# Deformable convolution: 72 gathers tap by tap in place of 56 gathers and four dense taps

## The chip, the cores and the metric

The program runs on the 8 cores of one Trainium2 chip. Each core computes one image of the batch; the cores exchange nothing. The metric is the device time of the slowest core in microseconds (us).

## The reference, cut to what matters

Four blocks follow one another on an image of 128 channels and 32 x 32 pixels: linear attention with two 3x3 convolutions, a position attention with softmax, a small bidirectional scan on the pooled image, and a bottleneck around a deformable convolution. The change lies in the last block and, with small matmuls, in the waits of the third.

```python
def _dcn(h, woff, boff, w2, b2):              # h: 32 channels
    off = conv3x3(h, woff) + boff             # 27 channels: 9 taps x (y, x), and 9 masks
    mask = sigmoid(off[:, 18:])
    y = o[:, :, 0] + base_y                   # base: the tap's place in a 3x3 window
    x = o[:, :, 1] + base_x
    samp = _bilinear(h, y, x) * mask          # 4 neighbours; a neighbour outside counts 0
    return einsum('bckhw,ock->bohw', samp, w2) + b2

h = relu(bn(conv1x1(x, w1)));  h = _dcn(h, ...)
h = relu(bn(h));               h = bn(conv1x1(h, w3));   return relu(h + x)
```

## The kernel before

Everything is written out by hand: each engine has its own instruction list, and semaphores tie them. The names below are those of the code.

**The third block's chain.** After the softmax block PE, DVE, ACT and POOL work on tiny steps in turn: group statistics (`gn_ps`, L530 and L532), the two input products (L534, L535), the first half of the product with w1 on the unchanged image (L538), the products for the scan (L540, L541), the output product (L543), and the second half of the product with w1 on the block's result (L548). Between them PE waits for DVE and ACT.

**The table.** The product with w1 is written by ACT and DVE into `S4`, four shifted copies of the 32 channels with a border of zeros (34 x 34 positions). So a column of `S4` holds the four neighbours of one sample. PE transposes `S4` in 11 tiles of 102 columns (L575), ACT and DVE copy them to `quads`, and one DMA from SP's queue (L265) writes `quad_table` to DRAM: 1,122 rows of 512 bytes, in 102 partitions.

**The index chain.** PE makes the offsets (`offsets`, L556) and turns them to 128 pixels by 27 (`offset_columns`, L564). DVE computes for each half of the image, in a row of small instructions (L1202 to L1231), the clamped position, its floor, the row of the table (`ix`) and the four weights of a sample (`wq`).

**The gathers.** POOL waits for the table and for `ix` and then issues one indirect DMA for each tap and tile of 128 pixels (L320): 128 rows of 512 bytes, the row of each partition by its own index. The image has 8 tiles. For tiles 0 to 3 all 9 taps are gathered, for tiles 4 to 7 the first 5: 4 x 9 + 4 x 5 = 56 gathers. A tile's gathers share a semaphore. DVE (`summed`) multiplies the rows of a tile with their weights (L1250) and adds the four neighbours (L1252, L1256), PE transposes the result (`turned`, L653) and multiplies with w2 (`convolved`, L667) and w3 (`projected`, L675), ACT and DVE finish the tile (`normed`, `finish`, `ended`).

**The dense taps.** For the second half of the image the last 4 taps are computed without a gather: ACT makes hat functions of the column and row positions (L868 to L886) from products that pick a tap's offsets (`pick_of`, L585), PE spreads the rows (`spread_rows`, L620), DVE multiplies (`samp`, L1279), and PE sums with w2 (`sampled`, L640). Per tap that is 8 steps of PE and DVE; the tiles that have been gathered are worked on in between. The sum `dsum` is then added to tiles 4 to 7 (L662). The result leaves in three DMAs of 256, 192 and 64 KB.

Of the kernel before, what the change touches and what calls it, by code (L numbers as in the profile page):

```python
# [5 lines left out]
F32 = mybir.dt.float32  # L6
F32R = mybir.dt.float32r
U32 = mybir.dt.uint32
ALU = mybir.AluOpType
# [5 lines left out]
N = H * W  # L15
# [10 lines left out]
QT = 11  # L26
QP = (H + 1) * QS // QT
INNER = 64

FEW = 5  # L30
DENSE = TAPS - FEW
EARLY = DENSE - 1
OFFS = 2 * TAPS + TAPS
GRID = 64
# [3 lines left out]
ROUND = float(2 ** 23)  # L38
# [5 lines left out]
        ("w1T", C), ("woff", 4 * 32), ("w2T", 3 * CB), ("w3T", C), ("base", T * 18),  # L44
        ("grid", HALF), ("pick", 3 * DENSE + 1), ("cell", 2), ("sum4", CB),
        ("c1b", 1), ("c2b", 1), ("gnw", 1), ("gnb", 1), ("bd", 1), ("bv", 1), ("boff", 1),
# [15 lines left out]
def build(nc, x, first, rest, convs, table, out):  # L62
    with ExitStack() as ctx:
# [56 lines left out]
        f1, h3 = Yf[96:128, 0], Yf[96:128, 1]  # L120
# [45 lines left out]
        gg = wt0  # L166
# [5 lines left out]
        G = sb("G", [128, T, 9, 128])  # L172
        sm = sb("sm", [128, 2, 9 * CB])
        sT = sb("sT", [128, 2, 3, 128])


        def halves(image):
            flat = image.rearrange("p a b -> p (a b)")
            return [flat[:, 0:HALF], flat[:, HALF:N]]

        offs, pick = xs[0:GRID + 3, 0, 0:HALF], xs[0:GRID + 3, 1, 0:3 * DENSE + 1]
        colhat, mask = halves(x3[:]), [U[:, 0:HALF], U[:, HALF:N]]
        dsum = colhat[1]
        late = work[:, QT * 128:]
        colw = [wa[:, 0:HALF], late[:, 0:HALF]]
        w2h = late[:, HALF:HALF + T * DENSE * CB].rearrange("p (t n) -> p t n", t=T)
        kvf = kvt[:].rearrange("p t c -> p (t c)")
        samp = [kvf[:, i * HALF:(i + 1) * HALF] for i in range(4)] + [E[:, 2, :], E[:, 3, :]] + halves(x2[:])
        rowhat, rowhi = E[0:2 * H, 0:2, :], f3[0:2 * H, :].rearrange("p (b n) -> p b n", b=2)
        spread = f2[0:2 * H, :]  # L190
        off4 = U
        hc = x1[0:CB].rearrange("p a b -> p (a b)")


        Gf = G[:].rearrange("p t k c -> p (t k c)")
# [5 lines left out]
        for n in ("x_in wa_in wt_in c_in zeroed wh wl xh xl kvt_ps kvt_sb ksq krn kn q_ps qh ql qsq qss_ps norm "  # L201
# [4 lines left out]
                  "tab_ps quads_a quads_v table_in off4_ps off4 hc off_ps offs w2h_ps w2h pick_ps spread_in "  # L206
                  "pick2_ps colabs colhat mask colw rowabs rowhat rowhi rowlo row_ps samp dense_ps dsum offT_ps "
                  "offT ixs wt1 em wq ix corner gw sm tr_ps sT sTlast dcn_ps h3 w3_ps o ob stored").split():
            S[n] = ctx.enter_context(nc.semaphore("s_" + n))
        gathered = [ctx.enter_context(nc.semaphore(f"s_gathered{t}")) for t in range(T)]  # L210
# [25 lines left out]
        SPREAD = (6, 7, 1)  # L236

        def tile_parts(t):

            return [(a, min(3, taps_of(t) - 3 * a) * CB) for a in range(-(-taps_of(t) // 3))]  # L240

        def tile_bank(t, step):

            if t < EARLY:
                return bank(2)[:, 3 * 128:] if step == 1 else bank(2)
            return bank(((4, 5, 6), (0, 2, 7))[(t - EARLY) % 2][step])

        def users_before(t):

            return t if t < EARLY else max(EARLY, t - 1)  # L250

        def taps_of(t):

            return TAPS if t < HT else FEW

# [3 lines left out]
        def _(sp):  # L259
# [6 lines left out]
            for part, (a, b) in enumerate(((0, 4), (4, 7), (7, 8))):  # L266
                sp.wait_ge(S["ob"], b)
                sp.dma_start(out[:, 128 * a:128 * b], res[:, 128 * a:128 * b]).then_inc(S["stored"], 16)
            sp.wait_ge(S["stored"], 16 * 3)

        @block.gpsimd
        def _(pool):
# [27 lines left out]
            for part in range(2):  # L300
                r = slice(H * part, H * part + H)
                pool.wait_ge(S["zeroed"], 14)
                if part == 1:
                    pool.wait_ge(S["spread_in"], 1)
# [1125 lines left out]
```

## Time and profile before

| | |
|---|---|
| runs of the kernel | 285.14, 285.99, 286.29 us; median 285.99 |
| the profiled execution | span 285.7 us on its slowest core, core 5 (the cores: 274.8 to 285.7) |
| PE, DVE, ACT, POOL busy | 61%, 42%, 28%, 23% of the span |
| gathers | 56, from 149.2 to 216.4 us (their issues, core 5) |
| DMA queue of the gathers | 38.3% of 16 engines over the span |

The span is the time from the first to the last instruction of the core, so it can be set beside the runs: it lies 0.3 us below their median. Times in rows count from the span's start on that row's core. A row of the timeline reads: start, duration, engine, line, operation, output<-input, shapes, count, and in brackets the idle time of the engine ahead of it with what ended it. PEclk is the granted TensorE clock: 0.50 is 1.2 GHz and 1.00 is 2.4 GHz, and values between are mixtures over the stretch.

### The profile page before, as it was taken

Reading aid. Unit: us, or ns where it says so; the run is one execution under the profiler, and the core shown is the slowest. Engines: PE = TensorE matmul, PEld = TensorE weight load, DVE = VectorE, ACT = ScalarE, POOL = GpSimd, SP = SyncE. Lnnn points to the kernel's source line nnn. Section 1 sums busy time; section 2 is a strip of 40 time slices with the busy share of each in tenths; the row PEclk is TensorE's granted clock in tenths of the full one; section 3 lists DMA queues with packets and bytes.
Section 4 is the critical chain, followed back from the end, with each engine's and each line's share of the span. In section 5 each row is a group of like instructions: output and inputs, shape, how many; then the busy total and the mean of one; then the engine's idle time right before and its main releaser. Section 6 shows DMA issues by size and latency. Waiting matters only on the chain.

```text
span 285.7 us, 1999 instructions; the slowest of 8 cores (274.8 to 285.7 us)
## 1 busy us (share of the span) xinstructions
PE 173.6 (61%) x667; PEld 97.7 (34%) x667; DVE 120.3 (42%) x249; ACT 80.9 (28%) x166; POOL 67.1 (23%) x82
## 2 busy tenths in 40 slices
PE   0599699999798983626678860102212259880555
PEld 0587477765262543312445220001000113330212
DVE  0564903238873035666587414000021067970340
ACT  2463401045545413313635400000220006130132
POOL 9000000000000014003017778777773000000000
PEclk9999999999958677655795555555555555986555
DMA  6900000000000000000027989989989898989621
GB/s 163 289 27 2 1 0 0 3 0 0 0 0 2 0 0 0 0 0 0 0 84 29 30 32 34 31 28 33 33 29 35 21 32 29 28 25 29 28 52 37
DMA packets 4082, 8.31 MB, mean 29 GB/s; under 512 B 1030, under 2 KB 2408, under 8 KB 3944
## 3 DMA queue, kind: packets, MB, share of 16 engines
q0 software_dynamic: 1792, 3.67, 38.3%
q1 hardware_dynamic: 1848, 2.21, 2.7%
q10 hardware_dynamic: 432, 2.30, 2.7%
q8 instruction: 5, 0.08, 0.1%
q14 instruction: 5, 0.04, 0.0%
HBM read 7.09 MB, written 1.10 MB: 29 GB/s over the span
## 4 chain that ended last, share of the span: by engine, by line
PE 48%; DVE 16%; issue 15%; another core or an unknown queue 10%; ACT 7%; DMA 3%; DVEq 0%; ACTq 0%
PE psum L402 9%; PE psum L620 4%; PE psum L640 3%; PE psum L429 3%; DMA wa<-in_first 3%; PE psum L330 2%; PE psum L481 2%; PE psum L473 2%; PE psum L440 2%; DVE kvt L1279 2%; PE psum L336 2%; PE psum L452 2%; PE psum L653 2%; PE psum L667 1%
## 5 line engine op out<-in xcount | busy, mean ns | idle before, releaser
L320 POOL DMA_INDIRECT G<-quad_table,ix x56 | 53.3, 951 | 28.7 <-issue 14.8
L620 PE MATMUL psum<-f 64*128 64x512 f32 x32 | 19.5, 675 | 51.1 <-issue 38.9
L620 PEld LDWEIGHTS psum<-f 64*128 64x128 f32 x32 | 8.2, 269 | 70.1 <-issue 55.0
L402 PE MATMUL psum<-attn,c 128*128 128x512 f32 x108 | 26.8, 409 | 3.1 <-ACT c L757 2.7
L293 POOL TENSOR_TENSOR work<-x 128x256 f32<-128x256 f32 x2 | 1.4, 718 | 102.3 <-DVE x L1104 102.3
L402 PEld LDWEIGHTS psum<-attn,c 128*128 128x128 f32 x108 | 20.3, 190 | 9.0 <-issue 3.4
L1250 DVE TENSOR_TENSOR G<-G,wq 128x1152 f32<-128x1152 f32 (+1 forms) x8 | 8.7, 1085 | 19.3 <-DMA G<-quad_table,ix 19.3
L868 ACT ACTIVATE x<-psum,wt 128x512 f32<-128x512 f32 x4 | 2.7, 687 | 49.3 <-remote 40.6
L1279 DVE TENSOR_TENSOR kvt<-psum,work 128x512 f32<-128x512 f32 x8 | 5.3, 684 | 20.2 <-issue 18.7
L667 PE MATMUL psum<-sT,wt 96*32 96x128 f32 (+1 forms) x40 | 8.7, 353 | 7.1 <-issue 7.0
L653 PE MATMUL psum<-wt,sm 128*96 128x128 f32 (+1 forms) x20 | 5.6, 396 | 11.2 <-DVE sm L1256 11.2
L330 PE MATMUL psum<-wkvq,xs 128*128 128x256 f32 x24 | 4.4, 362 | 10.2 <-DVE xs L950 10.2
L1071 DVE TENSOR_REDUCE mx<-psum 128x1 f32<-128x1024 f32 x8 | 9.5, 1220 | 2.6 <-PE psum L452 2.6
L1279 DVE TENSOR_TENSOR x<-psum,work 128x512 f32<-128x512 f32 x4 | 2.7, 687 | 15.7 <-remote 14.8
L429 PE MATMUL psum<-x1p,wf 128*96 128x512 f32 x36 | 9.1, 411 | 0.0
L903 ACT ACTIVATE Y<-psum,bnb,bns 32x128 f32<-32x128 f32 x8 | 3.6, 448 | 19.0 <-PE psum L667 11.9
L473 PE MATMUL psum<-f 96*128 96x512 f32 x16 | 8.0, 572 | 1.1 <-ACT E L797 1.1
L1279 DVE TENSOR_TENSOR E<-psum,work 128x512 f32<-128x512 f32 x4 | 2.7, 685 | 13.9 <-remote 11.7
L667 PEld LDWEIGHTS psum<-sT,wt 96*32 96x32 f32 (+1 forms) x40 | 4.4, 133 | 11.3 <-issue 10.1
L452 PE MATMUL psum<-f 96*128 96x512 f32 x16 | 7.2, 552 | 1.7 <-DVE mx L1071 1.7
L640 PE MATMUL psum<-kvt,work 128*32 128x512 f32 x32 | 7.7, 1062 | 0.0
L330 PEld LDWEIGHTS psum<-wkvq,xs 128*128 128x128 f32 x24 | 4.3, 273 | 10.1 <-DVE wkvq L950 10.1
(254 smaller groups left out, 341.3 us busy)
## 6 DMA issues: line engine op xcount, KB each, us to landing
wt<-in_rest ACTq DMA_DIRECT2D x1, 1287.0 KB, 13.9
G<-quad_table,ix POOLq DMA_INDIRECT x56, 54.8
G<-in_convs SPq DMA_DIRECT2D x1, 576.0 KB, 12.9
G<-in_convs ACTq DMA_DIRECT2D x1, 576.0 KB, 14.8
quad_table<-work SPq DMA_DIRECT2D x1, 561.0 KB
xin<-in_x SPq DMA_DIRECT2D x1, 512.0 KB, 7.0
wa<-in_first ACTq DMA_DIRECT2D x1, 385.0 KB, 7.5
out_x<-res SPq DMA_DIRECT2D x1, 256.0 KB, 3.4
```

Source lines behind the costliest of these rows:

```text
L320: pool.indirect_dma_start(G[:, t, k, :], None, table, bass.IndirectOffsetOnAxis(ap=ix[:, TAPS * t + k:TAPS * t + k + 1], axis=0)).then_inc ...
L330: m = mm(out, lhsT(i), rhs(j), start=start and n == 0, stop=stop and n == 2)
L402: m = mm(bank(banks[h]), cw[:, i, tap * C:(tap + 1) * C], attn[:, j, dy + HR * h:dy + HR * h + HR, dx:dx + W], start=n == 0, stop=n == 26)
L429: m = mm(bank(3 * h + n)[0:96, :], wf[:, i, dx].rearrange("p y r -> p (y r)"), x1p[:, part, image_rows(h), c0:c0 + W], start=dx == 0 and p ...
L452: m = mm(bank(b + h), f2[:, 128 * t:128 * (t + 1)], half_of(f3, h), start=True, stop=True)
L473: mm(softmax_bank(9 * g + 1 + j), f3[:, 128 * j:128 * (j + 1)], half_of(f2, g), start=True, stop=True)\
L620: mm(bank(SPREAD[u % 3]), spread[:, 128 * j:128 * (j + 1)], rowhi[:, d % 2], start=True, stop=True).then_inc(S["row_ps"], 1)
L640: m = mm(bank(3)[32 * g:32 * g + 32, :], w2h[:, j, d * CB:(d + 1) * CB], samp[j], start=d == 0 and half == 0, stop=d == DENSE - 1 and half ...
L653: m = nc.tensor.transpose(tile_bank(t, 0)[0:n, a * 128:(a + 1) * 128], sm[:, t % 2, 3 * CB * a:3 * CB * a + n], w("ident"))
L667: m = mm(tile_bank(t, 1)[0:CB, 0:128], w("w2T")[0:n, a * CB:(a + 1) * CB], sT[0:n, t % 2, a, :], start=a == 0 and t < HT, stop=a == len(pa ...
L1071: v.tensor_reduce(mx[:, t:t + 1], bank(b, 2), AX_X, ALU.max).then_inc(S["mx"], 1)
L1279: v.tensor_tensor(samp[j], bank(SPREAD[u % 3]), colw[d % 2], ALU.mult).then_inc(S["samp"], 1)
```

## The change

- **No dense taps.** `pick`, `grid`, the hat functions, `spread_rows`, `samp`, `sampled`, `dsum` and what prepares them are taken out of PE, ACT, DVE and POOL.
- **All 9 taps of all 8 tiles are gathered**, 72 gathers, tap by tap and not tile by tile. The list `parts` holds for each tap two parts of four tiles; the last tap has parts of four, two and two. Each part has its semaphore.
- **Samples outside.** DVE compares the clamped position with the unclamped one (`gg`, `vv`). Where they differ, the sample's weights become zero and its index becomes `own`, row 8p of the table for partition p, in place of the clamped position's row.
- **The table in 128-row blocks.** `QT`, `QP` go from 11 x 102 to 9 x 128: nine transposes, 1,152 rows, written from 128 partitions.
- **After the gathers** DVE handles a part in four instructions: weights, two sums, and a transpose by 32 x 32 blocks. PE then multiplies each tap, all 8 tiles at once, with a block-diagonal `w2d` into one bank; at the end one ReLU, four products with w3, four sums, four ReLUs and two DMAs of 256 KB, one from SP and one from ACT. POOL builds `w2d`.
- **Filler matmuls.** `running(b, n)` puts n matmuls of 512 columns, whose result nobody reads, ahead of six of PE's waits.

```diff
-QT = 11
-QP = (H + 1) * QS // QT
+QT = 9
+QP = 128
...
+        parts = [(k, a, b) for k in range(TAPS) for a, b in (((0, 4), (4, 8)) if k < TAPS - 1 else ((0, 4), (4, 6), (6, 8)))]
...
             pool.wait_ge(S["table_in"], 16)
-            for t in range(T):
-                if t % HT == 0:
-                    pool.wait_ge(S["ix"], t // HT + 1)
-                for k in range(taps_of(t)):
-                    pool.indirect_dma_start(G[:, t, k, :], None, table, bass.IndirectOffsetOnAxis(
-                        ap=ix[:, TAPS * t + k:TAPS * t + k + 1], axis=0)).then_inc(gathered[t], 16)
+            for n, (k, a, b) in enumerate(parts):
+                if k == 0:
+                    pool.wait_ge(S["ix"], a // HT + 1)
+                for t in range(a, b):
+                    pool.indirect_dma_start(G[:, k, t, :], None, table, bass.IndirectOffsetOnAxis(
+                        ap=ix[:, TAPS * t + k:TAPS * t + k + 1], axis=0)).then_inc(gathered[n], 16)
...
+            def running(b, n):
+                for _ in range(n):
+                    mm(bank(b), identr[:], half_of(xs[:, 0, :], 0), start=True, stop=True)
+            running(5, 8)
             pe.wait_ge(S["stat"], 1)
...
+            running(3, 8)
             pe.wait_ge(S["s4a"], 5)
             pe.wait_ge(S["s4v"], 3)
             offsets(0)
...
-            picked(0)
-            picked_masks(0)
-            picked_rows(0)
...
+            for k in range(TAPS):
+                pe.wait_ge(S["flip"], 2 * k + 2 + (k == TAPS - 1))
+                mm(bank(2)[:, 0:T * CB], w2d[:, k, :], flipped[k], start=k == 0, stop=k == TAPS - 1).then_inc(S["conv_ps"], 1)
+            pe.wait_ge(S["h3"], 1)
+            for a in range(4):
+                r = slice(32 * a, 32 * a + 32)
+                mm(bank(4 + a)[:, 0:T * CB], w("w3T")[r, :], h3[r, :], start=True, stop=True).then_inc(S["w3_ps"], 1)
...
-                v.tensor_scalar(uu[:, ts], uu[:, ts], 0.0, float(H + 1), ALU.max, ALU.min).then_inc(S["ixs"], 1)
+                v.tensor_scalar(uc[:, ts], uu[:, ts], 0.0, float(H + 1), ALU.max, ALU.min).then_inc(S["ixs"], 1)
...
+                v.tensor_tensor(gg[:, ts], uc[:, ts], uu[:, ts], ALU.is_equal).then_inc(S["ixs"], 1)
...
+                v.tensor_tensor(vv[:, ts], gg[:, ts, 0:18:2], gg[:, ts, 1:18:2], ALU.mult).then_inc(S["ixs"], 1)
...
+                v.scalar_tensor_tensor(ixf[:, ts], ixf[:, ts], vec("own"), vv[:, ts], ALU.subtract, ALU.mult).then_inc(S["ixs"], 1)
...
+                v.tensor_scalar(ix[:, HT * 9 * h:HT * 9 * (h + 1)], ixf[:, ts].rearrange("p a b -> p (a b)"), vec("own"), None,
+                                ALU.add).then_inc(S["ix"], 1)
...
+                v.tensor_tensor(em[:, ts], em[:, ts], vv[:, ts], ALU.mult).then_inc(S["wq"], 1)
...
+            for n, (k, a, b) in enumerate(parts):
+                dve.wait_ge(S["corner"], 4 * (a // HT) + 4)
+                dve.wait_ge(gathered[n], 16 * (b - a))
+                Gk = G[:, k, a:b]
+                four = Gk.rearrange("p t (g c) -> p t g c", g=4)
+                v.tensor_tensor(four, four, wq[:, a:b, k, :].unsqueeze(3).to_broadcast([128, b - a, 4, CB]), ALU.mult).then_inc(S["gw"], 1)
+                v.tensor_tensor(Gk[:, :, 0:64], Gk[:, :, 0:64], Gk[:, :, 64:128], ALU.add).then_inc(S["gw"], 1)
+                part = sm[:, n % 2, CB * a:CB * b]
+                v.tensor_tensor(part.rearrange("p (t c) -> p t c", c=CB), Gk[:, :, 0:32], Gk[:, :, 32:64], ALU.add).then_inc(S["sm"], 1)
+                v.transpose(flipped[k][:, CB * a:CB * b], part).then_inc(S["flip"], 1)
...
+    r["own"] = (8.0 * np.arange(128))[:, None]
```

PE's list in the third block before, from the group statistics to the offsets (`mv`, `gs` statistics, `work` the pooled image and the scan, `x` the image, `S` the four shifted copies, `wt` weights):

```order
L530 MATMUL psum<-mv,mean 128x1
L532 MATMUL psum<-gs,mean 128x1
L534 MATMUL psum<-work,wt 128x256
L535 MATMUL psum<-work,wt 128x256
L538 MATMUL psum<-x,wt 128x512 x2
L540 MATMUL psum<-work,wt 128x256
L541 MATMUL psum<-work,wt 128x256
L543 MATMUL psum<-work,wt 128x256
L548 MATMUL psum<-x,wt 128x512 x2
L556 MATMUL psum<-S,wt 32x512 x4
L575 MATMUL psum<-wt,S 102x128 x11
```

The same stretch of PE's list in the changed kernel, where L494 is the filler:

```order
L494 MATMUL psum<-xs,identr 128x512 x8
L499 MATMUL psum<-mv,mean 128x1
L501 MATMUL psum<-gs,mean 128x1
L494 MATMUL psum<-xs,identr 128x512 x4
L505 MATMUL psum<-work,wt 128x256
L506 MATMUL psum<-work,wt 128x256
L509 MATMUL psum<-x,wt 128x512 x2
L494 MATMUL psum<-xs,identr 128x512 x8
L512 MATMUL psum<-work,wt 128x256
L513 MATMUL psum<-work,wt 128x256
L494 MATMUL psum<-xs,identr 128x512 x10
L516 MATMUL psum<-work,wt 128x256
```

The order of the work is the same, with fillers between; two more groups of 8 stand around the product L522 (L548 before), and nine transposes of 128 columns follow in place of eleven of 102.

DVE's list before, behind the index chain's last instruction, at the first dense taps and the first gathered tile (`kvt`, `E`, `x` hold samples of the dense taps, `G` the gathered rows, `wq` their weights, `sm` the sums):

```order
L1231 TENSOR_TENSOR wq<-ay,wt 128x36 x4
L1265 TENSOR_TENSOR wa<-x,xin 128x512
L950 TENSOR_TENSOR f<-E,f 32x512
L1279 TENSOR_TENSOR kvt<-psum,wa 128x512 x4
L1279 TENSOR_TENSOR E<-psum,wa 128x512 x2
L1265 TENSOR_TENSOR work<-x,xin 128x512
L950 TENSOR_TENSOR f<-E,f 32x512
L1279 TENSOR_TENSOR x<-psum,wa 128x512 x2
L1279 TENSOR_TENSOR kvt<-psum,work 128x512
L1250 TENSOR_TENSOR G<-G,wq 128x1152
L1252 TENSOR_TENSOR G<-G 128x9x64
L1256 TENSOR_TENSOR sm<-G 128x288
```

DVE's list at the same place in the changed kernel (`kvt` and `E` now hold the sums and their transposes):

```order
L1005 TENSOR_TENSOR wq<-ay,wt 128x36 x4
L1013 TENSOR_TENSOR G<-G,wq 128x512
L1015 TENSOR_TENSOR G<-G 128x4x64
L1018 TENSOR_TENSOR kvt<-G 128x128
L1020 STREAM_TRANSPOSE E<-kvt 128x128
L1013 TENSOR_TENSOR G<-G,wq 128x512
L1015 TENSOR_TENSOR G<-G 128x4x64
```

The dense taps' instructions are gone, and the four instructions of a part repeat, 19 times in all.

## Rows read from the trace of the kernel before

**Rows 1.** The page: the span in 40 equal slices of 7.14 us (tenths busy).

```profile
POOL 9000000000000014003017778777773000000000
PEclk9999999999958677655795555555555555986555
DMA  6900000000000000000027989989989898989621
```

**Rows 2.** The page: the gathers' DMA queue: packets, MB, share of 16 engines.

```profile
q0 software_dynamic: 1792, 3.67, 38.3%
```

**Rows 3.** Line L320, core 5: duration ns min/median/max, first and last start us.

```profile
L320 POOL DMA_INDIRECT G<-quad_table,ix x56: 940/944/1118, 149.2 to 216.4; - x56
```

**Rows 4.** Timeline of DVE, core 1: the last two gathered tiles.

```profile
271.80 0.83 DVE L1250 TENSOR_TENSOR G<-G,wq 128x640 f32<-128x640 f32 x1 [5.17 <-DMA G<-quad_table,ix]
274.21 0.82 DVE L1250 TENSOR_TENSOR G<-G,wq 128x640 f32<-128x640 f32 x1 [0.43 <-DMA G<-quad_table,ix]
```

**Rows 5.** The gathers' queue on core 1: 250 to 256 us, then 272 to 274.

```profile
q0 software_dynamic: 87, 0.18, 96.9%
...
q0 software_dynamic: 34, 0.06, 17.6%
```

**Rows 6.** Timeline of POOL, core 7: the first gather.

```profile
154.15 1.12 POOL L320 DMA_INDIRECT G<-quad_table,ix  x1 [13.97 <-DMA quad_table<-work]
```

**Rows 7.** The page: matmuls of 512 columns in the first block's convolutions.

```profile
L402 PE MATMUL psum<-attn,c 128*128 128x512 f32 x108 | 26.8, 409 | 3.1 <-ACT c L757 2.7
```

**Rows 8.** Timeline of PE: three of the six waits (core 5), then core 0.

```profile
123.12 1.22 PE L540 MATMUL psum<-work,wt 128*128 128x256 f32 x2 [3.03 <-DVE work L1139]
...
128.64 1.22 PE L543 MATMUL psum<-work,wt 128*128 128x256 f32 x2 [3.45 <-DVE work L1156]
...
132.39 3.81 PE L548 MATMUL psum<-x,wt 128*128 128x512 f32 x4 [2.53 <-DVE x L1171]
...
123.25 0.70 PE L540 MATMUL psum<-work,wt 128*128 128x256 f32 x2 [2.13 <-DVE work L1139]
```

**Rows 9.** Stretches of 2 us, core 5: busy by engine, PEclk, DMA share, GB/s.

```profile
106.00:108.00 2.00, 2.00 (x7) 1.33 (x6) 0.00 (x0) 0.73 (x2) 0.24 (x1) 0.50 0.00 0
...
110.00:112.00 2.00, 0.35 (x2) 0.30 (x2) 1.39 (x5) 0.00 (x0) 1.47 (x3) 1.00 0.00 0
...
126.00:128.00 2.00, 0.00 (x0) 0.00 (x0) 1.91 (x4) 0.00 (x0) 0.00 (x0) 0.50 0.00 0
```

**Rows 10.** Timeline, core 5: the table's transposes, and the issue of its write.

```profile
139.72 2.59 PE L575 MATMUL psum<-wt,S 128*102 128x128 f32 x11
...
142.87 0.34 SPq L265 DMA_DIRECT2D quad_table<-work  x1
```

**Rows 11.** DMA on core 5, 142 to 150 us: 40 slices of 0.2 us, queue.

```profile
DMA  0000000003333343444444444444444510030000
...
q1 hardware_dynamic: 1128, 0.57, 24.3%
```

**Rows 12.** Timeline of core 0: a gather beside the first tile's weights.

```profile
170.58 1.36 DVE L1250 TENSOR_TENSOR G<-G,wq 128x1152 f32<-128x1152 f32 x1 [7.78 <-DMA G<-quad_table,ix]
170.98 1.78 POOL L320 DMA_INDIRECT G<-quad_table,ix  x1 [0.30 <-issue]
```

**Rows 13.** DVE's groups by form, core 5, 130 to 286 us: busy us, mean ns.

```profile
L1250 DVE TENSOR_TENSOR G<-G,wq 128x1152 f32<-128x1152 f32 x4 | 5.4, 1350 | 7.4 <-DMA G<-quad_table,ix 7.4
...
L1250 DVE TENSOR_TENSOR G<-G,wq 128x640 f32<-128x640 f32 x4 | 3.3, 820 | 11.9 <-DMA G<-quad_table,ix 11.9
...
L1252 DVE TENSOR_TENSOR G<-G 128x320 f32<-128x320 f32 x4 | 2.0, 492 | 0.1
...
L1256 DVE TENSOR_TENSOR sm<-G 128x160 f32<-128x160 f32 x4 | 1.3, 324 | 0.1
```

**Rows 14.** DMA issues, core 5: KB each, us from issue to landing.

```profile
out_x<-res SPq DMA_DIRECT2D x1, 192.0 KB, 1.9
out_x<-res SPq DMA_DIRECT2D x1, 64.0 KB, 1.6
```

More of the change, by code:

```diff
@@ L171, in build @@
         wq = sb("wq", [128, T, 9, 4])
[L172 to L186, printed above, removed]
-        kvf = kvt[:].rearrange("p t c -> p (t c)")
[L188 to L195, printed above, removed]
+        G = sb("G", [128, TAPS, T, 128])
+        w2d = sb("w2d", [128, TAPS, 128])
+        off4 = U
+        kvf = kvt[:].rearrange("p t c -> p (t c)")
+        flipped = [E[:, k // 2, (k % 2) * 256:(k % 2) * 256 + 256] for k in range(T)] + [kvf[:, 0:256]]
+        h3 = kvf[:, 256:512]
+        sm = kvf[:, 512:1024].rearrange("p (b n) -> p b n", b=2)
+        Gf = G[:].rearrange("p k t c -> p (k t c)")
         cstage = [Gf[:, n * 9 * C:(n + 1) * 9 * C] for n in range(2)]
@@ L234, in build, with res_rows @@
         ACT_SHIFTS = (2, 3)
[L236 to L254, printed above, removed]
+        def res_rows(a):
+            return res[:].rearrange("p (t a o) -> p a t o", t=T, a=4)[:, a]
         block = ctx.enter_context(nc.Block())
@@ L566, in offset_columns @@
                 m.then_inc(S["offT_ps"], 1)
+            running(3, 8)
             pe.wait_ge(S["s4a"], 5)
@@ L912, in _ @@
-            rows(0)
-            for n in range(3):
-                act.wait_ge(S["w2h_ps"], n + 1)
-                part = slice(3 * n, min(3 * n + 3, T))
-                cols = (part.stop - part.start) * DENSE * CB
-                a_(w2h[:, part, :].rearrange("p t c -> p (t c)"), bank((2, 3, 6)[n])[:, 0:cols], ACT.Copy).then_inc(S["w2h"], 1)
-            for d in range(DENSE):
-                if d < DENSE - 1:
-                    columns(d + 1)
-                    rows(d + 1)
-                if d >= 2:
-                    ended(d - 2)
-                if d >= 1:
-                    turned(d - 1)
-                    normed(d - 1)
@@ L942, in _ @@
-            ended(T - 1)
+            act.wait_ge(S["conv_ps"], TAPS)
+            a_(h3, bank(2)[:, 0:T * CB], ACT.Relu, scale=bns[:, 1:2], bias=bnb[:, 1:2]).then_inc(S["h3"], 1)
+            for a in range(4):
+                act.wait_ge(S["o"], a + 1)
+                a_(res_rows(a), res_rows(a), ACT.Relu, bias=bnb[:, 2:3]).then_inc(S["ob"], 1)
+            act.wait_ge(S["ob"], 4)
+            act.dma_start(half_of(out, 1), half_of(res, 1)).then_inc(S["stored"], 16)
         @block.vector
```

323 lines of the change are left out of this document (42 added, 281 removed).

## The prediction

> **What bounds the kernel now.** I read the forty slices first [rows 1]. Up to about 142 us PE is nearly always busy; from there to 270 us one line alone is full, DMA, while POOL stops early and PE is mostly idle at the lower clock of 1.2 GHz (PEclk 5). The stage of the deformable convolution, about half of the span, is therefore held by the gathers' queue, and not by the dense taps that PE, ACT and DVE compute beside it. The queue table says the same [rows 2]: 38.3% of 285.7 us is 109.4 us of all 16 engines for 56 gathers, 1.95 us per gather. POOL issues one in 1.21 us (0.94 and an idle of 0.27): its 56 start between 149.2 and 216.4 us [rows 3], yet DVE on core 1 still waits for the products of the last two tiles until 271.8 and 274.2 us [rows 4].
>
> Why is a gather so slow? On core 1, between 250 and 256 us, 0.18 MB keep the engines busy for 96.9%: 44 packets of 4 KB (eight rows of 512 bytes each), 93 us of engine time, 2.1 us each. Between 272 and 274 us the queue moves 0.06 MB for 17.6%, 15 packets in 5.6 us, 0.4 us each. Both are 30 GB/s [rows 5]. The same total comes through whether many engines ask or few, so the limit lies in what they read and not in the cost of a row on an engine. What they read can be counted from the reference's inputs: 99.8% of the sample positions lie outside the image, and the clamp of before sends 91% of a core's 7,168 reads to the four corner rows of the table, 36 to 48% of them to one row. In after, a sample that leaves the image reads row 8p of its own partition p, with its weight set to zero: 128 different rows in nearly every gather.
>
> **Head: the first gather.** In after the work behind the first gather is alike on all cores, so the core that starts gathering last should end last. That was core 7, at 154.15 us, against 149.2 on core 5 [rows 3, 6]; before, core 5 still ended last, by its queue. I sum from 154.15.
>
> Fillers: 46 matmuls of 512 columns. A stream of such matmuls takes 0.25 us each at full clock (26.8 us for 108) [rows 7], so about 0.5 at half. PE waits there 2.6, 1.7, 3.0, 3.5, 2.5 and 2.5 us (three of the six in [rows 8]); groups of 8, 4, 8, 10, 8 and 8 need 2.0, 1.0, 2.0, 2.5, 2.0 and 2.0 us at full clock and fit, but twice that at half clock and don't: PE runs in order, and each late group holds the matmul behind it by 0.4 to 1.5 us. The clock rows [rows 9] show that PE was fully busy from 106 to 108 us at 0.50 and had 1.00 from 110 to 112, and that 126 to 128, with PE idle, was at 0.50. The first fillers follow right on the last busy stretch, so most groups should find full clock. Gain: the 256-column product took 1.22 us on core 5 and 0.70 on core 0, where the clock was up [rows 8], 0.5 for each of three on the chain; of the 3.81 us at L548 the first half product saves 0.9, and the second then waits for DVE. That is 2.4 at best. I take 1.9, with the ends at a gain of 3 and a loss of 2.
>
> Table: 9 transposes in place of 11 (2.59 us, 0.24 each [rows 10]) save 0.5 at half clock, 1.2 with some of it at full clock; ACT's last copy has 128 columns, not 384. I take 0.8 (0.4 to 1.3). The write of the table goes from 142.87 to the first gather's 149.2 [rows 3, 10], 6.4 us, and POOL waits for it (as on core 7 in [rows 6]). In it the DMA line stands at 4 tenths, as if six or seven of 16 engines worked; 24.3% of 8 us is 31 us for 1,122 rows, 0.028 us each, so 187 rows on each of six make 5.2 us and leave 1.2 fixed [rows 11]. With 128 partitions I take all 16: 72 rows, 2.0 us, and the 1.2: a gain of 3.2 (2 to 3.8). The Trainium skill, "DMA: Bandwidth & Descriptors", section "Why a DMA increments its semaphore by 16 and not by 1", says that a transfer uses the largest count up to 16 that divides its slowest dimension, which for 102 is 6 and for 128 is 16; the 4 tenths agree. DVE's index chain has as many instructions as before and starts with the transposes' end, so it is done about when the table is. The removed copies and grids had idle engines around them: nothing. The new memset and copies on POOL lie in its idle time ahead of the sums: nothing. First gather: 154.15 - 1.9 - 0.8 - 3.2 = 148.25 us.
>
> **Gathers.** 72 starts 1.214 us apart: 71 x 1.214 + 0.94 = 87.1 us to the end of the last issue; some cores step by 1.247, which makes 89.5. DVE costs something on top. On core 0 a gather that starts inside L1250 (170.58 to 171.94) takes 1.78 us and not 0.94: it ends 0.82 after L1250 does [rows 12], as do the other two there that start in it. So a DVE instruction with two inputs in SBUF holds the gather that starts under it until it ends. In after each part of four tiles brings a product of 512 elements (0.69 us, on the line through 1,350 ns for 1,152 and 820 for 640 [rows 13]) and two sums (0.43 and 0.29, by the same rows), 1.4 us in every 4.9; one start should fall into it and wait about half of the product, 0.3 us. 18 parts end before the last issue: 5.4 us, bounds 0 and 0.6 each (10.8). The Trainium skill, "SBUF — State Buffer", section "Who interferes with whom", says that a DVE instruction with two SBUF inputs contends with a GpSimd instruction that reads SBUF; its lock by whole instructions agrees with these rows. Sum: 92.5. The dense taps go and give nothing by themselves: they hid behind the queue. What they covered, if the queue opens, is nothing that comes later: POOL's issues and the tail do not wait for them.
>
> **Tail**, from the end of the last issue: landing 1.0 (the 64 KB store, of a gather's size, lands 1.6 after its issue [rows 14], less what the issue covers); the last part on DVE with two tiles 0.43 + 0.29 + 0.23, and a transpose that the trace doesn't have, between a 32-column copy's 0.2 and a 64-column one's 0.3: 1.3 with hops; the last tap's product 1.3 to ACT (L540's 1.22 and a hop), relu 0.5, four products with w3T 1.3 if side by side, 3.6 if one after another; DVE adds 4 x 0.5, partly under them, ACT 0.5; the store of 512 KB on two queues 2.8 (192 KB took 1.9), the end 0.3. 11.4 us, from 10.3 to 12.5.
>
> **Sum.** 148.25 + 92.5 + 11.4 = 252.2 us of span. The span before, 285.7, stands 0.3 under the median of 285.99, so **252.4 us**. Best ends together: 154.15 - 8.1 + 87.1 + 10.3 = 243.5, less if no core starts as late as core 7. Worst: 154.15 - 0.4 + 89.5 + 10.8 + 12.5 = 266.6.
>
> **Rivals.**
> *The queue keeps its pace (slower).* If a gather costs the DMA engines what it did whatever it reads, 72 take 72 x 1.95 = 140.4 us at full use, 158 at the 2.2 of the wall clock: 148.25 + 140.4 + 10.4 = 299, or 317. It decides from 1.76 us per gather on, (285.7 - 148.25 - 10.4) / 72. For it: the rows of the partitions lie 4 KB apart, and if the slow thing is one part of the memory and not one row, they may share it. Against it: the 64 KB store writes 128 rows of 512 bytes just 4 KB apart and lands in 1.6 us [rows 14], though a write is no read; and packets of 0.4 us [rows 5]. The Trainium skill, "DMA: Bandwidth & Descriptors", section "Anatomy of one DMA", gives a SWDGE transfer 2.0 us and its bytes at 436 GB/s; read as a pace that is 2.15 us a gather and this rival. The packets of 0.4 us speak against it as a pace. Chance 0.10.
> *Part relief.* Spread reads still cost 1.3 to 1.75 us each: at 1.5, 148.25 + 108 + 10.4 = 267. Chance 0.11.
> *Cold fillers.* The clock stays low and the groups hold the chain: first gather 4 us later, 256. Chance 0.20.
> *The change doesn't do what it says:* the reads spread, but the time stays since POOL is slowed as much as the queue was; that takes 0.47 us more per gather, a hold on every one. Chance 0.01.
>
> **How the numbers follow.** My forecast has 0.58. Forecast and cold fillers fill 242 to 266, and some of the part relief lies below 268: range 241 to 268, with 0.8. Faster by over 0.5% (about what a measurement of this kernel tells from none): all but the first and the last rival and the upper end of part relief, 0.88; same 0.02; slower 0.10.
>
> **What would show it.** In the profile after: POOL full from about 148 to 240 us with gathers 1.21 to 1.3 apart; the DMA line well under 9 in these slices; DVE waiting for each part's gathers, the last just behind the last issue; the table written in about 3 us at 9 tenths; PEclk over 5 from 109 to 140 us; 10 to 12 us from the last issue to the end. Wrong if the DMA line stays at 9 and DVE's waits end further and further behind the issues, or if gathers take well over 1 us with DVE idle.

## The result, and the profile after

The changed kernel takes 250.59 us (median of four runs, 249.24 to 253.4) against 286.08 beside it. One of the four, the one of 253.4, fell in the slower state, and the ratio of 0.874 (95% interval 0.869 to 0.879) is of the fast runs alone. The forecast was 252.4 (241 to 268). The profiled execution took 249.24 us; its spans are 237.9 to 247.4, the longest on core 5.

The page of the changed kernel: the slices (6.2 us each) and the gathers' queue, as [rows 1, 2] before.

```profile
POOL 9100000000000000025004067777777777777300
PEclk9999979999998587779979965555555555555555
DMA  7910000000000000000000311112121211112102
...
q0 software_dynamic: 2304, 4.72, 6.7%
```

The 9s of the DMA line are gone. 72 gathers keep all 16 engines busy for 6.7% of 247.4 us, 0.23 us each, where 56 took 1.95 each [rows 2]. POOL now stands full from the first gather to the last. Line L283, the gathers' line, on core 5 and then core 0 (duration ns min/median/max, first and last start), as [rows 3]:

```profile
L283 POOL DMA_INDIRECT G<-quad_table,ix x72: 940/944/1128, 143.1 to 230.1; - x72
```

```profile
L283 POOL DMA_INDIRECT G<-quad_table,ix x72: 941/947/1134, 144.7 to 234.1; - x72
```

From first start to last end that is 88.0 us on core 5 and 90.4 on core 0. Cores 0, 2, 4 and 6 step by 1.25 us, the others by 1.22.

**Head.** The timeline of core 5 from the product of y0 to the first gather (as [rows 8, 10]; L494 is a group of fillers):

```profile
115.23 0.70 PE L505 MATMUL psum<-work,wt 128*128 128x256 f32 x2 [1.03 <-DVE work L903]
...
122.33 0.70 PE L512 MATMUL psum<-work,wt 128*128 128x256 f32 x2 [2.39 <-DVE work L914]
...
123.13 4.23 PE L494 MATMUL psum<-xs,identr 128*128 128x512 f32 x10
127.36 0.70 PE L516 MATMUL psum<-work,wt 128*128 128x256 f32 x2
...
137.22 1.20 PE L547 MATMUL psum<-wt,S 128*128 128x128 f32 x9
...
139.13 0.39 SPq L232 DMA_DIRECT2D quad_table<-work  x1
...
143.10 1.13 POOL L283 DMA_INDIRECT G<-quad_table,ix  x1 [9.48 <-DMA quad_table<-work]
```

Each 256-column product takes 0.70 and not 1.22. The nine transposes take 1.20 where eleven took 2.59. Nearly all fillers ran in 0.3 us; only the group of ten met a lower clock (0.69 on average from 124 to 128 us), took 4.23 and ended just as L516 started. The DMA view of core 5, 139 to 147 us in slices of 0.2 us, shows the write of the table on 16 engines [rows 11]:

```profile
DMA  0000069888889994002000000000045000026000
...
q1 hardware_dynamic: 1168, 0.59, 23.1%
```

**Tail.** The timeline of core 0, from POOL's last issue:

```profile
234.11 0.94 POOL L283 DMA_INDIRECT G<-quad_table,ix  x1 [0.30 <-issue]
...
236.73 0.43 DVE L1013 TENSOR_TENSOR G<-G,wq 128x256 f32<-128x256 f32 x1 [1.20 <-DMA G<-quad_table,ix]
...
238.08 1.22 PE L558 MATMUL psum<-kvt,w2d 128*128 128x256 f32 x2 [8.16 <-DVE kvt L1020]
...
241.87 1.70 ACT L715 ACTIVATE res<-res,bnb 128x256 f32<-128x256 f32 x4 [1.97 <-DVE res L1025]
243.60 0.35 SPq L234 DMA_DIRECT2D out_x<-res  x1
```

11.65 us from the last issue's end to the end of the span, 11.65 to 11.9 on six cores. On core 7 it is 14.0, and on core 5 16.3, with the same work:

```profile
233.72 0.22 DVE L1018 TENSOR_TENSOR kvt<-G 128x64 f32<-128x64 f32 x1
234.92 0.24 DVE L1020 STREAM_TRANSPOSE kvt<-kvt 128x64 f32<-128x64 f32 x1 [0.98 <-DVE kvt L1018]
...
240.19 0.91 ACT L715 ACTIVATE res<-res,bnb 128x256 f32<-128x256 f32 x2 [1.97 <-DVE res L1025]
242.21 0.51 ACT L715 ACTIVATE res<-res,bnb 128x256 f32<-128x256 f32 x1 [1.12 <-DVE res L1025]
243.66 0.51 ACT L715 ACTIVATE res<-res,bnb 128x256 f32<-128x256 f32 x1 [0.94 <-remote]
```

DVE stands for 0.98 us behind its own instruction, ACT for 1.12 and 0.94 behind sums that are long done; "remote" is the profile's word for a wait whose end no record explains. The forecast knew nothing of these gaps. Four of the experiments are about them.

### The profile page after: what moved, and what is told of

It is laid out like the page before. It is cut to its first block, busy times and chain, and to the rows that moved or that the text cites. A ratio compares the mean times of both kernels' runs of the same rounds, so it can differ in the third digit from the quotient of the medians.

```text
span 247.4 us, 1640 instructions; the slowest of 8 cores (237.9 to 247.4 us)
## 1 busy us (share of the span) xinstructions
PE 130.9 (53%) x527; PEld 84.4 (34%) x527; DVE 107.1 (43%) x257; ACT 55.3 (22%) x112; POOL 82.8 (33%) x100
## 4 chain that ended last, share of the span: by engine, by line
PE 41%; POOL 17%; DVE 16%; issue 15%; DMA 5%; ACT 4%; DVEq 1%; another core or an unknown queue 0%; SPq 0%; ACTq 0%
POOL G L283 17%; PE psum L365 11%; PE psum L293 4%; PE psum L392 4%; PE psum L444 2%; PE psum L436 2%; DMA wa<-in_first 2%; DVE G L1013 2%; PE psum L403 2%; PE psum L299 2%; PE psum L415 2%; DVE work L912 2%; DMA quad_table<-work 1%; PE psum L494 1%; PE psum L457 1%
## 5 line engine op out<-in xcount | busy, mean ns | idle before, releaser
L283 POOL DMA_INDIRECT G<-quad_table,ix x72 | 68.8, 956 | 28.6 <-issue 19.2
L558 PE MATMUL psum<-E,w2d 128*128 128x256 f32 x16 | 9.7, 711 | 74.1 <-issue 48.9
L1013 DVE TENSOR_TENSOR G<-G,wq 128x512 f32<-128x512 f32 (+1 forms) x19 | 12.6, 664 | 55.1 <-DMA G<-quad_table,ix 52.1
L558 PEld LDWEIGHTS psum<-E,w2d 128*128 128x128 f32 x16 | 4.0, 311 | 79.3 <-issue 51.9
L494 PE MATMUL psum<-xs,identr 128*128 128x512 f32 x46 | 14.9, 470 | 0.0
L494 PEld LDWEIGHTS psum<-xs,identr 128*128 128x128 f32 x46 | 9.9, 220 | 3.1 <-issue 1.0
L1015 DVE TENSOR_TENSOR G<-G 128x256 f32<-128x256 f32 (+1 forms) x19 | 7.8, 413 | 0.6
L275 POOL TENSOR_TENSOR res<-x 128x512 f32<-128x512 f32 x2 | 2.6, 1292 | 16.0 <-DVE x L946 16.0
L392 PEld LDWEIGHTS psum<-x1p,wf 128*96 128x96 f32 x36 | 5.9, 164 | 3.0
L834 DVE COPY Y<-psum 32x512 f32<-32x512 f32 (+3 forms) x9 | 5.9, 654 | 2.3 <-PE psum L392 2.0
(219 smaller groups left out, 235.9 us busy)
## 6 DMA issues: line engine op xcount, KB each, us to landing
G<-in_convs SPq DMA_DIRECT2D x1, 576.0 KB, 11.5
```

What stands on the lines that cost most here:

```text
L283: pool.indirect_dma_start(G[:, k, t, :], None, table, bass.IndirectOffsetOnAxis(ap=ix[:, TAPS * t + k:TAPS * t + k + 1], axis=0)).then_inc ...
L392: m = mm(bank(3 * h + n)[0:96, :], wf[:, i, dx].rearrange("p y r -> p (y r)"), x1p[:, part, image_rows(h), c0:c0 + W], start=dx == 0 and p ...
L494: mm(bank(b), identr[:], half_of(xs[:, 0, :], 0), start=True, stop=True)
L558: mm(bank(2)[:, 0:T * CB], w2d[:, k, :], flipped[k], start=k == 0, stop=k == TAPS - 1).then_inc(S["conv_ps"], 1)
L834: v.tensor_copy(Y[s, i, to, :], image(bank(3 * h + n)[s, :], W)[:, fr, :]).then_inc(S["Yv"], 1)
L1013: v.tensor_tensor(four, four, wq[:, a:b, k, :].unsqueeze(3).to_broadcast([128, b - a, 4, CB]), ALU.mult).then_inc(S["gw"], 1)
```

## Experiments

The experiments ran on several chips, each beside the kernel before (286.6 to 290.7 us there). Two theories stood first: that the rows that are read set the queue's pace, and the rival that the queue was freed by taking the dense taps away.

### The reads back on the corner rows

```diff
-  v.scalar_tensor_tensor(ixf[:, ts], ixf[:, ts], vec("own"), vv[:, ts], ALU.subtract, ALU.mult)
+  v.tensor_scalar(ixf[:, ts], ixf[:, ts], float(W * QS + W), None, ALU.min)
   ...
-  v.tensor_scalar(ix[...], ixf[...], vec("own"), None, ALU.add)
+  v.tensor_copy(ix[...], ixf[...])
```

> The changed kernel with one step undone: a sample outside the image reads the clamped row of the table again (91% of the reads on the four corner rows) and not the row of its partition; its weight stays zero, so the output is the same. Still 72 gathers and no dense taps. Theory (the reads of a few hot rows set the queue's pace): the DMA line goes back to 9 tenths from about 145 us to the end, 1.95 to 2.2 us a gather; with a first gather at 144.7 and 11.7 us behind the last one, a span of 297 to 315 us, slower than the kernel before. Rival (the queue is faster because the dense taps on PE, DVE and ACT are gone, or because the table is written in 128-row blocks): stays at 247 to 251 us, DMA line at 1 to 2.

Measured: 315.62 us (314.0 to 317.0), 1.10 times the kernel before (1.093 to 1.110). Its page:

```profile
DMA  6700000000000000016798999999989999965301
...
q0 software_dynamic: 2304, 4.72, 42.7%
```

On core 5, (314.6 - 144.2 - 11.7) / 72 = 2.20 us a gather, with no dense tap in the kernel. This one step makes the difference between 250 and 315, and the rest of the change without it would have been a loss.

### That step alone in the kernel before

```diff
 (in the kernel before; its taps, 102-row blocks and waits stay)
+  r["own"] = (8.0 * np.arange(128))[:, None]
+  v.tensor_tensor(gg, uc, uu, ALU.is_equal); vv = gg of y times gg of x
+  ixf = (ixf - own) * vv;  ix = ixf + own;  em = em * vv
```

The floor of the position is computed as in the changed kernel too; the diff is cut to the step that is meant.

> The kernel before with that one step alone: a sample outside the image reads row 8p of the table with weight zero; 56 gathers, the dense taps, 102-row blocks and no fillers as before. Theory: the queue opens, POOL's last issue ends at about 149.3 + 56 x 1.25 = 219 us as before, and what comes last is the work of the tiles on PE and DVE, which had 68 us of PE in the 146 us of this stage: a span of 230 to 245 us, under the changed kernel, since 16 issues of 1.22 to 1.25 us (20 us) fewer stand on POOL. Rival (the 72 gathers without dense taps are what opened the queue): 280 to 286 us with the DMA line at 9.

Measured: 277.92 us, 0.971 of the kernel before (0.961 to 0.981). The queue is open (the page: 4.6% of the engines and not 38.3%, the DMA line at 1 to 2), so that half of the theory holds. But the time is neither forecast. The spans by core:

```profile
die 0 (median of its cores): 268.8 us, clock 0.717
die 1 (median of its cores): 233.3 us, clock 0.716
```

Die 1 ends where the theory said or sooner (226.8 to 235.9 against 230 to 245). The granted clocks are alike, so it is not the clock that parts the dies. On die 0 the same program stops in the middle of the dense taps, with the queue open. Core 3:

```profile
168.59 1.22 PE L622 MATMUL psum<-f 64*128 64x512 f32 x2
176.49 0.69 DVE L1282 TENSOR_TENSOR kvt<-psum,work 128x512 f32<-128x512 f32 x1 [8.49 <-remote]
...
201.24 0.49 ACT L901 ACTIVATE sT<-psum 96x384 f32<-96x384 f32 x1 [14.64 <-remote]
...
226.70 0.69 DVE L1282 TENSOR_TENSOR x<-psum,work 128x512 f32<-128x512 f32 x1 [32.78 <-remote]
```

Steps in this stretch follow one another at 2.91 us (178.67, 181.59, 184.50, 187.41, 190.33), twice 1.455; until 169 and from about 233 on the same steps run without a gap, while POOL's gathers stand at 150.8 to 219.9 and keep their pace throughout. So on the die with the gaps freed reads gain little while the dense taps stay. The trace of the kernel before has them too, on cores 4 to 7; from core 5's waits, 150 to 262 us (total, times, longest):

```profile
ACT x L868 <- remote: 40.6, 1, 40.6
...
DVE x L1279 <- remote: 17.4, 2, 14.8
...
ACT sT L899 <- remote: 14.6, 1, 14.6
...
DVE E L1279 <- remote: 11.7, 1, 11.7
```

Its cores 0 to 3 have no such wait; there DVE waits for gathers up to the end [rows 4]. On cores 4 and 5 it does both: after the gaps it caught up and then waited for the last gathers again, on core 5, the slowest, until

```profile
273.61 0.83 DVE L1250 TENSOR_TENSOR G<-G,wq 128x640 f32<-128x640 f32 x1 [3.01 <-DMA G<-quad_table,ix]
```

On cores 6 and 7 no such wait comes behind the gaps. So the queue and the work held up by the gaps ended about equally late, and the two limits hid one another.

### Many instructions beside the gathers, and few

```diff
+  def beside(cols, n):
+      for _ in range(n):
+          mm(bank(3)[:, 0:cols], identr[:], xs[:, 0, 0:cols], start=True, stop=True)
   for k in range(TAPS):
+      beside(16, 32)        # the other run: beside(512, 8)
       pe.wait_ge(S["flip"], ...)
```

> The changed kernel with 288 short matmuls (16 columns, results unused) added on PE while POOL gathers: 32 ahead of the product of each tap. In the kernel before with own rows the engines of one die stood for 1.45 us and multiples of it with nothing in the records that ended the wait, 20 us after dense taps and gathers had begun to run together; the changed kernel shows such gaps on two cores in the tail alone (0.98, 1.2, 1.1, 0.95 us). Theory by count (many instructions beside the gathers bring the gaps on): the gaps return on the cores of one die, the taps' products fall behind the gathers, and the slowest core ends 5 to 40 us later, at 255 to 290 us. Rival by load (it is the dense taps' work itself, or the gathers' data, not the count): PE is idle there, 32 short matmuls take 6 to 7 us of 9.8 per tap, no change, 250 us.

> The same place, but 72 matmuls of 512 columns, eight ahead of the product of each tap: a quarter of the instructions, 3.4 us of busy PE per tap. Theory by count: no or little change, 250 to 252 us, with gaps as in the changed kernel's tail. Rival by load: as slow as the run with 288 short ones, or slower.

Measured: 304.76 us with 288 short matmuls, 262.08 with 72 long ones (286.55 the kernel before). In the first the cores of die 0 end at 295 to 301 and those of die 1 at 238 to 249; from the last issue to the end 62.8 to 69.8 us on die 0 and 11.7 to 12.0 on die 1. Core 1, PE (PEld is its weight load), 28 us behind the first gather:

```profile
170.68 0.17 PE L499 MATMUL psum<-xs,identr 128*128 128x16 f32 x1 [1.87 <-issue]
...
172.14 0.28 PEld L499 LDWEIGHTS psum<-xs,identr 128*128 128x128 f32 x1 [2.64 <-issue]
...
173.60 0.17 PE L499 MATMUL psum<-xs,identr 128*128 128x16 f32 x1 [2.75 <-issue]
...
175.04 0.29 PEld L499 LDWEIGHTS psum<-xs,identr 128*128 128x128 f32 x1 [2.62 <-issue]
```

One instruction of PE in 1.46 us, loads and matmuls alike, whatever they do; only at 247.8, 17 us behind POOL's last issue (231.1), the pace is back, and what was left then takes 53 us. With 72 long matmuls the same sets in later: the medians are 255.5 us on die 0 and 244.2 on die 1. That is 43 us better than with 288, but no "little change": a quarter of the instructions is enough to bring the gaps on, 69 to 80 us behind the first gather on die 0. With 288 the time is also longer than the 290 us that the expectation allowed. On die 1, 288 matmuls cost nothing, so they are not too much work for PE. These two runs alone don't part the number of instructions from the busy time: on core 5, which shows no gaps, PE is busy for 7.9 us in 10 with the short matmuls and for 4 to 5 with the long ones. The next run does.

### Fewer instructions beside the gathers

```diff
-  v.tensor_tensor(Gk[:, :, 0:64], Gk[:, :, 0:64], Gk[:, :, 64:128], ALU.add)
-  v.tensor_tensor(part, Gk[:, :, 0:32], Gk[:, :, 32:64], ALU.add)
-  v.transpose(flipped[k][:, CB * a:CB * b], part)
+  v.tensor_reduce(part, Gk.rearrange("p t (g c) -> p t c g", g=4), AX_X, ALU.add)
+  v.transpose(flipped[k][:, 0:CB * b], sm[:, k % 2, 0:CB * b])   # once per tap; per part in the last
```

> The changed kernel with fewer DVE instructions beside the gathers: the two sums over a sample's four corners become one reduction, and the transpose of a tap covers all eight tiles, once (49 DVE instructions in this stage, not 76); gathers, products and the rest the same. Theory by count (the gaps in the tail of the cores of one die come from the instructions beside the gathers): the gaps of 0.95 to 1.2 us disappear on all cores, 11.3 to 11.9 us from the last issue to the end, and the slowest core ends 2 to 4 us earlier, 246.5 to 249 us; the shorter sum of the last part is 0.2 us of it. Rival (those gaps have another cause): no change, 250 us, or slower, if the reduction holds gathers.

> The changed kernel itself, unedited, beside the others on the same chip: 249 to 252 us, with gaps of about 1 us in the tail of some cores of one die alone.

Measured: 249.52 us (248.6 to 249.7, six runs) against 251.27 (250.65 to 253.3, six runs) for the changed kernel on the same chip; to the kernel before there 0.859 (0.855 to 0.863) and 0.865 (0.861 to 0.869). No run of the one reaches the fastest of the other. From last issue to end the unedited kernel takes 16.7 and 15.8 us on cores 5 and 7 and 11.8 to 12.1 on the others; with 49 instructions all eight cores take 11.7 to 12.1. The gaps are gone, as the theory by count said. That it is the count and not the busy time, the first lines of the two pages tell (unedited, then with the reduction):

```profile
PE 130.7 (52%) x527; PEld 84.1 (34%) x527; DVE 107.2 (43%) x257; ACT 55.2 (22%) x112; POOL 83.2 (33%) x100
```

```profile
PE 130.7 (54%) x527; PEld 84.1 (34%) x527; DVE 111.0 (45%) x230; ACT 54.9 (22%) x112; POOL 82.0 (34%) x100
```

With 27 instructions fewer DVE is busier by 3.8 us. The kind of instruction changed as well, one input in place of two, but above the added matmuls brought the gaps on with DVE's instructions unchanged. The issues of the gathers got shorter too, 87.3 to 89.95 us against 88.1 to 90.65. In the profiled executions the longest span fell by 3.2 us, from 249.9 to 246.7, although core 1 starts gathering only at 147.7. The time fell by less, since it lies 2.9 us above that span with 49 instructions and 1.8 in the unedited kernel; why is not shown. By 0.7% this version is faster than the changed kernel.

### The fillers, and the table's blocks

```diff
   def running(b, n):
-      for _ in range(n):
+      for _ in range(0):
```

and in a kernel of its own

```diff
-QT = 9
-QP = 128
+QT = 11
+QP = (H + 1) * QS // QT
```

> The changed kernel without its 46 filler matmuls, all else the same. From the product of y0 to the first gather the changed kernel takes 27.6 to 28.1 us on all cores, the kernel before 35.8 to 36.4; of this 8.2 us about 3.6 lie behind the transposes of the table. Theory: the fillers gave the other 4.4, so this stretch grows to about 32.2 us and the time by 4 us, to 254 to 255. The forecast's own size for them, 1.9 us: 252.5. Rival (the groups give nothing, the matmuls between them are paid by waits anyway): no change, 250 to 251.

> The changed kernel with the table in 11 blocks of 102 rows again, written from 102 partitions, and 11 transposes; all else the same. Theory: the write takes 6.4 us and not 4.0, the two transposes and the wider last copy another 0.5 to 1.2, and nothing covers them: first gather 2.9 to 3.6 us later, the time 253.5 to 254.2. Rival (DVE's index chain ends so little before the write that the write is covered): under 1.8 us, since the indices are there 1.8 us before the first gather.

Measured: 253.76 us without fillers (ratio 0.886, 0.880 to 0.891), 252.65 with 102-row blocks (0.883, 0.877 to 0.888). The unedited kernel did not run on this chip, so the stretches and not the times carry the reading. The stretches of the head in the profiled executions, means of the eight cores in us, from first starts:

| from, to | before | changed | no fillers | 102 rows |
|---|---|---|---|---|
| product of y0, offsets | 22.87 | 21.21 | 23.02 | 21.10 |
| offsets, first transpose | 1.30 | 1.00 | 1.32 | 0.99 |
| first transpose, issue of the write | 3.12 | 1.91 | 2.57 | 1.96 |
| issue, first gather | 6.54 | 3.75 | 3.89 | 6.57 |
| sum | 33.83 | 27.87 | 30.81 | 30.63 |

The 35.8 to 36.4 us in the first expectation were counted in the kernel before from L532, a product of the statistics, and not from the product of y0, L534: the head gave 5.96 us, not 8.2, and the 4.4 built on it was wrong. The fillers give 2.9: 2.1 in the chain, 0.7 in transposes at the higher clock. The blocks give 2.8 (expected 2.9 to 3.6), all in the write; two more transposes cost 0.05 at full clock, and the index chain covers nothing.

### One row, and eight rows in two orders

```diff
-    r["own"] = (8.0 * np.arange(128))[:, None]
+    r["own"] = np.zeros((128, 1), f)                          # one row
+    r["own"] = np.arange(128)[:, None] % 8.0                  # eight rows, neighbours differ
+    r["own"] = (128.0 * (np.arange(128) // 16))[:, None]      # eight rows, neighbours share
```

> The changed kernel, but every sample outside the image reads one and the same row, row 0, with weight zero (99.8% of the reads; the output is the same). Theory (a row of the table gives its bytes to one reader after another, so the hottest row sets the pace): with the four corners the hottest row had 36 to 48% of the reads and a gather cost 2.0 to 2.2 us; with 99.8% it costs 2.1 x 100 / 42 = 5 us, 72 of them 360 us, a span near 510 us. If only the sum over the hot rows counts (91% on four rows), 2.3 us a gather, 320 us. Rival (no hot rows): 250 us.

> The changed kernel, but an outside sample of partition p reads row p mod 8: eight neighbouring rows, 4 KB of the table together, each with 16 of the 128 reads of a gather; the output is the same. Theory by rows: the hottest row has 12.5% of the reads and not 42%, 2.1 x 12.5 / 42 = 0.6 us a gather, under POOL's 1.22 to 1.25, so the time stays at 247 to 252 us and the queue's share of the engines rises from 6.7% to at most 20%. Rival by stretches of memory (what is slow is a small piece of the memory and not a row, so eight rows in 4 KB are as slow as one): as in the run with one row, well over 300 us.

> The changed kernel, but an outside sample of partition p reads row 128 x (p div 16): again eight rows with 16 of the 128 reads of a gather each, but now 16 neighbouring partitions share a row (and the rows lie 64 KB apart, not 512 bytes); the output is the same. With p mod 8 (neighbours read different rows) eight rows cost no more than 128 rows, 6.7% of the engines' time. By the hottest row's share of a gather's reads (12.5% in both): the same again, 246 to 252 us. By the order of the reads (what is slow is the same row again in the next read): slow like the runs with one row or with the four corners, 1.9 to 3.0 us of all engines per gather, 310 to 400 us.

Measured: 405.9, 250.3 and 269.5 us, a single execution each. The queue on their pages, in this order:

```profile
q0 software_dynamic: 2304, 4.72, 54.0%
```

```profile
q0 software_dynamic: 2304, 4.72, 6.7%
```

```profile
q0 software_dynamic: 2304, 4.72, 24.6%
```

With their spans (404.1, 248.5, 267.7) that is 3.03, 0.23 and 0.91 us of all engines per gather; the four corner rows made 1.87. On the clock of the wall one row makes (404.1 - 144.7 - 11.7) / 72 = 3.44 us a gather, 19 GB/s, so both forecasts for one row (5 us, 2.3 us) were off. Eight neighbouring rows cost no more than 128: a small stretch of memory is not what is slow. The last pair tells that the share of the hottest row is not the whole either: with the same 12.5%, the order in which neighbours share rows costs four times the engines' time and makes the queue fall behind POOL again. The two runs differ in the order and also in the distance of the rows (512 bytes, 64 KB), so which of these it is stays open.

### A product moved under a gather's start

```diff
   dve.wait_ge(gathered[n], 16 * (b - a))
+  v.tensor_copy(x1[:].rearrange("p a b -> p (a b)")[:, 0:512], bank(0))
   ...
   v.tensor_tensor(four, four, wq[...], ALU.mult)
```

> The changed kernel with one DVE instruction more ahead of each product of the gathered rows: a copy of 512 columns from PSUM into an unused buffer, 0.69 us, so that the product starts 0.85 to 0.95 us after a gather's start and not 0.13 to 0.2. Theory (a product holds the gather that starts under it, and in the changed kernel it starts under none, since the landing of its own gathers sets its time): now one gather per part starts in the product and is held by 0.3 us, 72 issues take 5 to 6 us longer (94 to 96 us), and the tail 0.7 us. Rival (products don't hold gathers; what was seen before had to do with the full queue): the issues keep 88 to 90.5 us, only the tail grows by 0.7 us. The cores of the die without gaps decide.

Measured: 260.64 us. On cores 0 to 3, which show no gaps there, the issues take 90.9 to 93.4 us against 88.5 to 90.65 in the unedited kernel on the same chip: 1.3 to 3.2 more, 2.3 on average. Core 0, DVE's product (L1014) and the gather beside it:

```profile
162.16 0.68 DVE L1014 TENSOR_TENSOR G<-G,wq 128x512 f32<-128x512 f32 x1
162.45 1.21 POOL L283 DMA_INDIRECT G<-quad_table,ix  x1 [0.30 <-issue]
...
173.02 1.11 POOL L283 DMA_INDIRECT G<-quad_table,ix  x1 [0.30 <-issue]
```

The first gather ends at 163.66, 0.82 after the product, as in [rows 12]. On core 0 17 gathers start under a product, and all end 0.81 to 0.83 behind it; in the changed kernel none starts under one. So products do hold the gathers that start under them; by 0.1 to 0.5 each, and in sum by less than half of the 5 to 6 us expected, since a gather that starts late in the product loses little. Cores 4 to 7 have 18.6 to 23.5 us behind the last issue where cores 0 to 3 have 12.7 to 13.0: with 19 instructions more the gaps grow, and they make most of the 9 us of the time.

## Why the prediction was right, and where it was not

The time came within 1.8 us, in part by luck: on core 5, the slowest, three terms missed by about 5 us each, the first gather and the issues down and the tail up, and the step from span to time gave back 1.5. In sums as the prediction made them: forecast 148.25 + 92.5 + 11.4 = 252.2; core 5 had 143.10 + 87.97 + 16.33 = 247.4, core 0 144.69 + 90.36 + 11.65 = 246.7.

**The queue: right.** The limit was which rows are read. The run with the clamp gives the rival of a queue that keeps its pace its 315 us, at the 2.2 us a gather that the prediction took from the wall clock; with own rows a gather costs 0.23 us and POOL's issue is the bound. The point at which it decides, 1.76 us, was never near. Cold fillers did not come: PEclk on core 5 was 0.69 to 1.00 from 108 to 140 us.

**The head's gains: right as a sum.** 5.96 us against 5.9: fillers 2.0 in the chain (forecast 1.9), preparation 1.2 (0.8), write 2.8 (3.2). Of the preparation 0.55 is there without fillers and 0.66 comes with them; that is the forecast's 0.5 at half clock and its 1.2 with full clock, between which it took 0.8. At full clock being nine is worth only 0.05. For the write, the Trainium skill, "DMA: Bandwidth & Descriptors", section "Why a DMA increments its semaphore by 16 and not by 1", takes 16 engines for 128 partitions where 102 get 6; the DMA line at 8 to 9 tenths in place of 4 [rows 11] agrees.

**The core that starts last: missed, 148.25 against 144.7.** "I sum from 154.15" took core 7's late start for a property of the kernel. The head of all cores is alike; what differs is when the product of y0 comes, 120.3 on core 7 before, 109.9 to 117.1 in the changed kernel. It goes with the clock that each core is granted upstream, though no run changed that clock alone. The same 5 us on the changed kernel's core 3 (first gather 137.9) and core 0 (144.7) show it, PEclk third from the end:

```profile
100.00:105.00 5.00, 4.13 (x27) 3.33 (x26) 2.84 (x5) 1.66 (x3) 1.11 (x2) 1.00 0.00 0
```

```profile
100.00:105.00 5.00, 5.00 (x18) 2.00 (x19) 0.18 (x1) 1.10 (x3) 0.00 (x0) 0.55 0.00 0
```

**DVE's hold on the gathers: mechanism right, size missed, 5.4 us against 0.6 to 1.6.** The step "one start should fall into it and wait about half of the product" took starts and products to fall at random. It failed: they don't, as core 5 shows:

```profile
149.35 0.94 POOL L283 DMA_INDIRECT G<-quad_table,ix  x1 [0.27 <-issue]
149.56 0.69 DVE L1013 TENSOR_TENSOR G<-G,wq 128x512 f32<-128x512 f32 x1 [4.04 <-DMA G<-quad_table,ix]
150.28 0.42 DVE L1015 TENSOR_TENSOR G<-G 128x256 f32<-128x256 f32 x1
150.57 0.96 POOL L283 DMA_INDIRECT G<-quad_table,ix  x1 [0.27 <-issue]
```

The part's own landing starts the product, some 2.6 us after the part's last gather and just behind another's start; the product then lies between two starts, and the sum is nearly over at the second. Moved by some 0.6 us, products hold gathers after all, to 0.82 us behind the product's end as in the kernel before. The Trainium skill, "SBUF — State Buffer", section "Who interferes with whom", says that a DVE instruction with two SBUF inputs contends with a GpSimd instruction that reads SBUF; the 17 held gathers of core 0 agree. What is left of the hold goes with the sums: with a reduction in their place the issues are 0.7 to 1.2 us shorter on average.

**The tail: right on six cores (11.65 to 11.9 against 11.4), missed on two (14.0, 16.3).** The terms were right; the gaps were in no row that I had read.

**The dense taps: right beside the full queue, wrong beside the open one.** "The dense taps go and give nothing by themselves: they hid behind the queue" fits the slowest core, where the last gathers came behind the taps (273.61). But I read the waits on cores 0 and 1 and called the stage the queue's on all cores; on cores 4 to 7 PE, ACT and DVE stood for up to 40.6 us at waits that no record ends. With the reads freed and the taps kept, the slowest core stays at 273.5. The taps were a second limit on that die, nearly as late as the first; only without them does the freed queue count there in full, and the 16 gathers more, 20 us of POOL, are the cheaper price. The forecast's time didn't suffer, because its sum was of a kernel without taps.

**Span to time: 0.3 us forecast, 1.8 measured** (249.24 to 247.4), which brought the sum back up. The 0.3 set the span of one execution beside the median of others; within one execution of the changed kernel the time lies 1.8 to 1.9 us above the longest span in all four runs.

## What to carry to other kernels

Before a gather is costed by its bytes, count how many of its rows are the same row, and give the indices that don't matter different ones; here that alone separates 315 from 250 us. Read the waits on a core of each die: a wait with no recorded end on some cores, and another limit on the rest, can hide one another, and then one edit alone pays little or nothing (278 us with the reads alone, 315 with the rest alone). Beside a long run of gathers put few, wide instructions: 27 fewer took the gaps out of the tail.

## What was not expected of the hardware

- Reads of one 512-byte row came at 19 GB/s per core, of four corner rows at about 30, of eight rows shared by blocks of 16 partitions at about 47, and of eight rows in turn as fast as POOL asks, 52.
- On the cores of one die, in no profile of both, engines fell to one instruction in about 1.46 us once gathers had run for a while, the earlier the more instructions ran beside them: after 13 to 20 us with the dense taps, 27 with 288 short matmuls, 69 to 80 with 72 long ones, and only in the tail with the changed kernel's 76 of DVE and nine products. The pace came back 7 to 17 us behind the last gather. POOL itself was not slowed: in the runs with 288 and with 72 matmuls its issues take 88 to 91 us on either die. What makes the engines wait is not shown; no run set out to test more than the count. The Trainium skill, "NOTIFIC — the notification-queue block", section "7.1 Overflow: three behaviours, one of which stalls the engine", tells of a full queue of records that can be set to stall the engine that fills it. No run here shows whether that is so, since all of them are recorded.
- On the other die the kernel before with own rows and dense taps ends at 226.8 to 235.9 us, its slowest core 11.5 us before the changed kernel's slowest: with fewer instructions for the dense taps a mixture of both could win there too. That was not tried.
